# Layer-1 projection on tiles of one node type, gathered and scattered by node number

## The diff under test

The rows of x are sorted by node type into at most 28 tiles of one type each. `dispatch` works out each node's place; `experts_by_tile` scatters the node numbers into a table `nid_d`, loads it, and stores x to `x_d`; `project1` gathers each tile's rows by node number, takes the statistics and scales itself, picks the weights by a register, and scatters Q and the K/V results back by node number; Q is loaded to SBUF at its end. `ln_scales` before `project1` goes. Of the 132 `sort_d` scatters 112 move into the expert tiles and 20 into `finish1`. Tables for the unused places are filled in `sort_edges`.

```diff
-SCAT = (56, 100, 124)
+SCAT = (56, 100, 124, 236)
+T1 = 4
+XT1 = (N + T1 * (P - 1)) // P
@@ sort_edges
+                g.dma_start(k.x_d[NP:].rearrange("(j p) f -> p j f", p=P), bc(zero[:, 0:D].unsqueeze(1), (P, XT1, D))
+                            ).then_inc(s_bared, 16)
...
+                g.dma_start(k.nid_d.rearrange("(j p) f -> p j f", p=P), trash[:, :].unsqueeze(2),
+                            allow_slow_non_contiguous=True).then_inc(s_bared, 16)
@@ experts_by_tile
+                sp.wait_ge(s_ids, 16 * NT)
+                sp.dma_start(k.nid[:, :].unsqueeze(2), k.nid_d[0:XT1 * P].rearrange("(j p) f -> p j f", p=P),
+                             allow_slow_non_contiguous=True).then_inc(s_nid, 16)
...
+                def store_x(g):
+                    sp.wait_ge(s_x, 2 * g + 2)
+                    row = g * GROUP * P
+                    sp.dma_start(k.x_d[row:row + GROUP * P].rearrange("(t p) d -> p t d", p=P),
+                                 k.x[:, g * GROUP:(g + 1) * GROUP, :]).then_inc(s_xst, 16)
...
+                for t in range(NT):
+                    g.indirect_dma_start(k.nid_d, bass.IndirectOffsetOnAxis(tslot_i[:, t:t + 1], 0), ids1[:, t:t + 1], None,
+                                         bounds_check=(XT1 + 1) * P - 1, oob_is_err=True).then_inc(s_ids, 16)
                 for j in range(XT):
                     g.wait_ge(s_yk, j + 1)
                     g.indirect_dma_start(k.y2_d, ...)
+                    for t in range(edge, min(edge + 2, SCAT[3])):
+                        g.indirect_dma_start(k.sort_d, ..., k.gpair[:, t, :], ...).then_inc(s_sorted, 16)
...
-                    for t in range(g * GROUP, (g + 1) * GROUP):
-                        row_stats(k, e, t, s_bn)
@@ project1
-            scatter_edges(k, block, SCAT[2], GT)
+                for b in range(2):
+                    sp.wait_ge(s_qst[b], 16 * (XT1 // 2))
+                sp.dma_start(qres, k.q_d[0:NP].rearrange("(t p) d -> p t d", p=P)).then_inc(s_qin, 16)
...
+                for j in range(AHEAD):
+                    fetch(j)
+                for j in range(XT1):
+                    if j + AHEAD < XT1:
+                        fetch(j + AHEAD)
+                    to = bass.IndirectOffsetOnAxis(k.nid[:, j:j + 1], 0)
+                    g.wait_ge(s_qk, j + 1)
+                    g.indirect_dma_start(k.q_d, to, qs[:, j % 2, :], None, ...).then_inc(s_qst[j % 2], 16)
+                    g.wait_ge(s_od, 4 * (j + 1))
+                    g.wait_ge(s_oa, 4 * (j + 1))
+                    g.indirect_dma_start(kv_to, to, stage[:, j % 2, :, :].rearrange("p r d -> p (r d)"), None,
+                                         ...).then_inc(s_st[j % 2], 16)
...
-                        for m in range(4):
-                            for n in range(T):
-                                for h in range(2):
-                                    ins = pe.matmul(pk[:, m * P:(m + 1) * P],
-                                                    w[:, m // 2, n, h, (m % 2) * P:(m % 2 + 1) * P],
-                                                    xm[:, j, n, h, :], ...)
...
+                    for n in range(3):
+                        for h in range(2):
+                            to = pk[:, n * D:(n + 1) * D] if n < 2 else pq[:, 0:D]
+                            ins = pe.matmul(to, xt[:, j % 2, h, :], w[:, n, bass.ds(kind, 1), h, :].rearrange("p a d -> p (a d)"),
+                                            start=(h == 0), stop=(h == 1))
...
+                    for m in range(4):
+                        ins = pe.transpose(pv[:, m * P:(m + 1) * P], kvs[:, j % 2, m * P:(m + 1) * P], k.ident[:, :])
@@ finish1
+            scatter_edges(k, block, SCAT[3], GT)
@@ build
-                ln_scales(k)
-                project1(k, queries, w, ntype)
+                project1(k, queries, w, of_type)
```

More of the change, by code:

```diff
@@ L141, in setup @@
     k.ag_d = k.dram("ag_d", [GE + 1, 24])
+    k.x_d = k.dram("x_d", [NP + XT1 * P, D])
+    k.q_d = k.dram("q_d", [NP + XT1 * P, D])
+    k.nid_d = k.dram("nid_d", [(XT1 + 1) * P, 1], I32)
     k.gs_d = k.dram("gs_d", [NP, 20])
@@ L441, in _ @@
                             allow_slow_non_contiguous=True).then_inc(s_bared, 16)
-                g.wait_ge(s_bared, 32)
+                g.wait_ge(s_zero, 1)
+                g.dma_start(k.x_d[NP:].rearrange("(j p) f -> p j f", p=P), bc(zero[:, 0:D].unsqueeze(1), (P, XT1, D))
+                            ).then_inc(s_bared, 16)
+                g.dma_start(k.q_d[N:NP], zero[0:NP - N, 0:D]).then_inc(s_bared, 16)
+                for half in range(2):
+                    g.dma_start(k.kvr_d.rearrange("(n r) d -> n (r d)", r=8)[N:NP, half * 8 * D:(half + 1) * 8 * D],
+                                zero[0:NP - N, 0:8 * D]).then_inc(s_bared, 16)
+                g.wait_ge(s_bare, 3)
+                g.dma_start(k.nid_d.rearrange("(j p) f -> p j f", p=P), trash[:, :].unsqueeze(2),
+                            allow_slow_non_contiguous=True).then_inc(s_bared, 16)
+                g.wait_ge(s_bared, 112)
             @block.tensor
@@ L1554, in dispatch @@
         pw, pn = k.ps(c, "pw"), k.ps(c, "pn")
+        tslot_i, ids1, of_type = by_type
+        ntype = k.sb(c, "ntype", [P, NT], I32)
+        kind = k.sb(c, "kind", [P, NT])
+        typ = k.sb(c, "typ", [P, NT, T1])
+        ttot = k.sb(c, "ttot", [P, T1, NT])
+        tgoes = k.sb(c, "tgoes", [P, T1, NT])
+        tupto = k.sb(c, "tupto", [P, T1, NT])
+        tfull_i = k.sb(c, "tfull_i", [P, T1], I32)
+        tfull = k.sb(c, "tfull", [P, T1])
+        tbase = k.sb(c, "tbase", [P, T1])
+        tslot = k.sb(c, "tslot", [P, NT, T1])
+        tplace = k.sb(c, "tplace", [P, NT])
+        tspare = k.sb(c, "tspare", [P, 1])
+        tlater = k.sb(c, "tlater", [1, T1 - 1, 32])
+        tof_f = k.sb(c, "tof_f", [1, 32])
+        ptw, ptn = k.ps(c, "ptw"), k.ps(c, "ptn")
+        s_typ, s_tcnt = k.sem("types_chosen"), k.sem("types_counted")
         s_b, s_v, s_d, s_e, s_const, s_o, s_cnt = [k.sem(x) for x in
@@ L1594, in _ @@
                 pe.matmul(pn[:, 0:NT * E], ones[:, :], rows, start=True, stop=True).then_inc(s_cnt, 1)
+                pe.wait_ge(s_typ, 1)
+                rows = typ[:, :, :].rearrange("p t x -> p (t x)")
+                pe.matmul(ptw[:, 0:NT * T1], before[:, :], rows, start=True, stop=True)
+                pe.matmul(ptn[:, 0:NT * T1], ones[:, :], rows, start=True, stop=True).then_inc(s_tcnt, 1)
             @block.vector
@@ L1660, in _ @@
                 e.sem_inc(s_go, 1)
-def experts_by_tile(k, of_tile, w1, w2, ahead):
+                done(e.tensor_copy(kind[:, :], ntype[:, :]))
+                done(e.tensor_tensor(typ[:, :, :], bc(k.iota[:, 0:T1].unsqueeze(1), (P, NT, T1)),
+                                     bc(kind[:, :].unsqueeze(2), (P, NT, T1)), ALU.is_equal))
+                done(e.tensor_scalar(typ[:, NT - 1, :], typ[:, NT - 1, :], real[:, 0:1], None, ALU.mult))
+                e.sem_inc(s_typ, 1)
+                done(e.memset(tgoes[:, :, :], 1.0))
@@ new lines, in _ @@
+                done(e.memset(tgoes[:, :, 0:1], 0.0))
+                done(e.tensor_scalar(tspare[:, :], k.pcol[:, :], float(XT1 * P), None, ALU.add))
+                done(e.scalar_tensor_tensor(tspare[:, :], real[:, :], 0.0, tspare[:, :], ALU.is_equal, ALU.mult))
+                e.wait_ge(s_tcnt, 1)
+                done(e.tensor_copy(ttot[:, :, :], ptn[:, 0:NT * T1].rearrange("p (t x) -> p x t", x=T1)))
+                done(e.tensor_tensor_scan(flat(tupto), flat(tgoes), flat(ttot), 0.0, ALU.mult, ALU.add))
@@ new lines, in _ @@
+                done(e.tensor_scalar(tfull[:, :], tupto[:, :, NT - 1], float(P - 1), None, ALU.add))
+                done(e.tensor_copy(tfull_i[:, :], tfull[:, :]))
+                done(e.tensor_scalar(tfull_i[:, :], tfull_i[:, :], -P, None, ALU.bitwise_and))
+                done(e.tensor_copy(tfull[:, :], tfull_i[:, :]))
+                done(e.tensor_tensor_scan(tbase[:, :], ones[:, 0:T1], tfull[:, :], 0.0, ALU.mult, ALU.add))
+                done(e.tensor_tensor(tbase[:, :], tbase[:, :], tfull[:, :], ALU.subtract))
@@ new lines, in _ @@
+                done(e.tensor_tensor(tupto[:, :, :], tupto[:, :, :], ttot[:, :, :], ALU.subtract))
+                done(e.tensor_tensor(tupto[:, :, :], tupto[:, :, :], bc(tbase[:, :].unsqueeze(2), (P, T1, NT)), ALU.add))
+                done(e.tensor_tensor(tslot[:, :, :], ptw[:, 0:NT * T1].rearrange("p (t x) -> p t x", x=T1),
+                                     tupto[:, :, :].rearrange("p x t -> p t x"), ALU.add))
+                done(e.tensor_tensor(tslot[:, :, :], typ[:, :, :], tslot[:, :, :], ALU.mult))
@@ new lines, in _ @@
+                done(e.tensor_reduce(tplace[:, :], tslot[:, :, :], AX, ALU.add))
+                done(e.tensor_tensor(tplace[:, NT - 1:NT], tplace[:, NT - 1:NT], tspare[:, :], ALU.add))
+                done(e.tensor_copy(tslot_i[:, :], tplace[:, :]))
```

(230 more changed lines are left out.)

109 lines of the change are left out of this document (29 added, 80 removed).

## The computation

```python
def _typed_matmul(x, W, node_type):
    all_t = jnp.einsum('ni,tio->tno', x, W)
    return all_t[node_type, jnp.arange(x.shape[0])]
k = _typed_matmul(h, k_linears, node_type).reshape(n, N_HEADS, D_K)
q = _typed_matmul(h, q_linears, node_type).reshape(n, N_HEADS, D_K)
v = _typed_matmul(h, v_linears, node_type).reshape(n, N_HEADS, D_K)
q_att = jnp.einsum('nhd,rhde->rnhe', q, relation_att)
v_msg = jnp.einsum('nhd,rhde->rnhe', v, relation_msg)
...
attn_score = jnp.sum(q_att[etype, col_idx] * k[row_idx], axis=-1)
...
x = x + _L1_gnn_ref(_layernorm(x, axis=-1), ...)
```

## Where the time went without the edit

| what | value |
|---|---|
| measured time, median of 3 | 3274.41 us |
| profiled execution, its time | 3268.68 us |
| profiled execution, its span | 3267.0 us |
| granted TensorE clock, mean | 0.869 of full |
| PE / DVE / ACT / POOL busy | 2406.4 / 1896.5 / 1199.7 / 1649.9 us |
| DMA, mean over the span | 145 GB/s, 475.30 MB |
| first and last start of the projection's copies out of PSUM | 1500.7 and 1860.0 us |

### One profiled run, no edit

The page is one execution under the profiler, slowest core; times in us unless marked ns, Lnnn a source line. Parts: engine busy times, 40 slices in busy tenths (PEclk is TensorE's granted clock), DMA queues, the critical chain, the costliest instruction groups (busy, mean ns, idle before and its releaser), DMA issues. The chain is left out here.

```text
span 3267.0 us, 43672 instructions
## 1 busy us (share of the span) xinstructions
PE 2406.4 (74%) x13060; PEld 1903.6 (58%) x13060; DVE 1896.5 (58%) x3808; ACT 1199.7 (37%) x3089; POOL 1649.9 (51%) x1586
## 2 busy tenths in 40 slices
PE   1686888888864178858999878888787979999000
PEld 0564676666643145536777656666665879999000
DVE  7754999999984022243232279999997631111436
ACT  0332566566532033321222255666563023333002
POOL 1046777777654411116720077777772017777332
PEclk9998988888885599988999988989998969999555
DMA  5425888888703231132333487878873022222213
GB/s 168 111 83 185 251 256 245 252 251 246 216 6 124 82 103 49 49 110 104 144 142 141 160 247 244 249 242 248 245 245 101 0 52 72 59 46 47 68 43 136
DMA packets 218123, 475.30 MB, mean 145 GB/s; under 512 B 54325, under 2 KB 102884, under 8 KB 213948
## 3 DMA queue, kind: packets, MB, share of 16 engines
q0 software_dynamic: 95776, 256.51, 26.7%
q1 hardware_dynamic: 122140, 216.27, 19.8%
HBM read 368.67 MB, written 103.95 MB: 145 GB/s over the span
## 5 line engine op out<-in xcount | busy, mean ns | idle before, releaser
L867 POOL DMA_INDIRECT kv<-kvr_d,step_rel x440 | 470.5, 1069 | 344.6 <-POOLq L86 210.8
L867 POOL DMA_INDIRECT kv<-kv_d,step_src x440 | 471.7, 1072 | 144.7 <-issue 143.5
L976 PE MATMUL pm<-kv,pick 128*128 128x264 f32 (+1 forms) x1760 | 522.4, 447 | 4.9 <-issue 3.2
L963 PE MATMUL pq<-acc,hot 128*128 x1760 | 451.8, 403 | 36.3 <-ACT hot L898 23.3
L976 PEld LDWEIGHTS pm<-kv,pick 128*128 128x128 f32 x1760 | 362.7, 216 | 91.6 <-issue 20.3
L963 PEld LDWEIGHTS pq<-acc,hot 128*128 128x128 f32 x1760 | 353.4, 205 | 101.2 <-issue 46.3
L613 POOL DMA_INDIRECT sort_d<-gpair,gplace x256 | 253.6, 991 | 268.7 <-POOLq L86 187.6
L1033 DVE TENSOR_TENSOR prod<-pq,kv 128x1024 f32<-128x1024 f32 x220 | 268.6, 1221 | 70.3 <-DMA kv<-kv_d,step_src 20.6
L2295 POOL DMA_INDIRECT rs<-gs_d,pair x256 | 260.2, 1016 | 83.9 <-issue 83.9
L1051 DVE TENSOR_TENSOR kv<-kv 128x512 f32<-128x512 f32 x440 | 283.6, 686 | 16.0 <-ACT kv L945 14.7
L905 ACT ACTIVATE gap<-iota,step_neg 128x128 f32<-128x128 f32 x880 | 278.5, 390 | 0.0
(11 more groups left out here) (435 smaller groups left out, 3957.1 us busy)
## 6 DMA issues: line engine op xcount, KB each, us to landing
loc<-loc_d SPq DMA_DIRECT2D x220, 256.0 KB, 4.8
kvr_d<-stage SPq DMA_DIRECT2D x25, 2048.0 KB
y_d<-y SPq DMA_DIRECT2D x100, 128.0 KB
ybuf<-y_d SPq DMA_DIRECT2D x5, 2560.0 KB, 9.9
tab<-tab_d SPq DMA_DIRECT2D x336, 32.2 KB
row<-low_d SPq DMA_DIRECT2D x32, 256.0 KB, 3.1
w<-in_W SPq DMA_DIRECT2D x2, 4096.0 KB
xs_d<-bare POOLq DMA_DIRECT2D x1, 7482.0 KB, 33.0
```

Source lines behind the costliest of these rows:

```text
L867: g.indirect_dma_start(kv[:, s % (RG * Q), 0:2 * D], None, kv_d, bass.IndirectOffsetOnAxis(idx_all[:, s:s + 1], 0), bounds_check=last_row, ...
L963: ins = pe.matmul(pq[n % 2][:, r * D:(r + 1) * D], hot[:, n % 2, r * P:(r + 1) * P], flat[:, W0:][:, bass.ds(node[0][n % 4 * 2 + r // 2], ...
L976: ins = pe.matmul(pm[n % 3][:, 0:W], pick[:, m % 2, 2 * i + r, :], kv[:, s, D:D + W], start=(r == 0), stop=(r == 1))
```

## Timing with the edit

The edit saved 3.3% of the run time.

The kernel after the change took 3164.75 us (median of 4 runs, 3161.2 to 3169.7) against 3272.38 us before (4 runs): ratio 0.9674, 95% interval 0.9649 to 0.9699, some 108 us less.

A forecast was written before the change was run, and what follows sets the result against it. The prediction took DMA to become the projection's limit at 10.0 us a tile, in TensorE's place; -92 + 22 + 10 + 10 - 6 + 6 = -50 us gave 3225 us likeliest, 8 in 10 between 3190 and 3265.

The forecast's parts named there:

- TensorE set the pace before: Layer-1 projection: a tile's store every 14.9 us, matmuls 15.1 us together; with one type a tile TensorE needs some 7.7 us.
- the transfers would become the limit: Projection loop after the change: 2.36 MB a tile at 236 GB/s, 10.0 us; 280 us against 372, 92 us gained.
- the 42 us given back: Costs set against the projection loop's gain of 92 us: 22 + 10 + 10 - 6 + 6.
- the strongest way to a slower kernel: Projection's indirect store at 180 GB/s: 13.1 us a tile, 367 us for 28, nothing gained, 3311 us; chance of slower 0.08.
- 22 us at the two ends of the projection: Loading all Q after the last scatter, 14 us; start waiting for gather, statistics and normalising, 8 us more.
- 10 us for the 25 scatters of node numbers: Start of experts stage: 25 scatters at 1.3 us on GpSimd, 32 us, about two thirds hidden by four buffers.
- 10 us for storing x: Storing x again (3.2 MB) and waiting for it, beside the last additions: about 10 us lost.
- 6 off for the scales and statistics that went: The scale stage and the row statistics that go save 6 us.
- 6 us for the fills and slower scatters: Fills of the new tables and slower scatters in a shared queue cost 6 us.

## Afterwards

### Why the prediction was right in direction and wrong in size

The main cause of the measured 108 us is the smaller product. Before, TensorE multiplied each tile by the K, V and Q weights of all four types and set the pace of the projection at 14.9 us a tile, busy 359.6 of 360 us. With one type a tile it needs 7.42 us, and 28 tiles cost 156 us less in the loop than 25 had. When each product of the new kernel was run four times over and nothing else changed, a tile took 14.71 us again and the kernel 3380 us.

- The prediction said that TensorE set the pace before, and that its work would fall to some 7.7 us a tile with 12 pieces for K/V and Q and 16 for the relations. Right: 7.42 us, with PE busy 97% of the loop.
- It then said that the transfers would become the limit, since a store of 2.1 MB moves at about 236 GB/s, 8.9 us, and 2.36 MB a tile would take 10.0 us. **This is the step that failed.** The 236 came from a row of averages over slices of 9 us, and one whole store inside a slice averages 2.1 MB/9 us = 233 GB/s however fast it goes. In slices of 0.65 us the same trace shows a store at 403 GB/s, 5.2 us. After the change the loop moved 305 GB/s on the mean; with each tile stored twice it moved 399 GB/s for 293 us, at 10.75 us for 4.46 MB. So 2.36 MB take some 5.9 us, less than TensorE's work, and the loop came to 7.42 us a tile and not 10.0: it gave 156 us and not 92. These 64 us make up the whole miss of 60. With 403 in place of 236 the prediction's own sum takes TensorE's 7.7 us a tile: 28 tiles are 216 us, 156 less than 372, and with the 42 us given back -114 us in all, near the measured 108.
- It named as the strongest way to a slower kernel an indirect store of 16 KB rows at 180 GB/s. No row had shown such a rate, and nothing of it was seen; indirect scatters carried the 399 GB/s.
- It gave back 22 us at the two ends of the projection, 8 for the gather and statistics in front and 14 for the load of Q behind. Right: 7.3 us and 12.5 us were measured, 20 together.
- It gave back 10 us for the 25 scatters of node numbers ahead of the expert tiles, reckoned from GpSimd's time to issue them (32 us, two thirds hidden). The expert tiles took 17.7 us longer, all of it lost by the fourth tile. The time to issue was right (the 25 took 32 us), but it accounts for only 2.7 us of the 11.3 by which the first result scatter came later. The rest is a cost that the prediction left out: while these 4-byte scatters are in flight, other transfers are slow (row loads of 15.0 us there and not 4.4). Spread over the tiles they cost 59 us more, with GpSimd less than half busy.
- It gave back 10 us for storing x and took 6 off for the scales and statistics that went. Near: 2.2 us in all.
- It gave 6 us for the fills and slower scatters. The edge sort alone got 12.4 us longer. With the largest fill moved away from it the next stage started 6.1 us earlier, but the kernel was no faster beyond the noise; the rest of the 12.4 us stays open.

Set against the sum: the loop gave 156 us and not 92; what was given back was 51 us (20 at the ends of the projection, 31.5 ahead of it) and not 42; the last stages gained 2.7. 156 - 51 + 3 = 108.

### What to carry to other kernels

A GB/s row is an average over its slice: before a peak in it is taken as the speed of a transfer, compare it with bytes of one transfer divided by the slice, and if the two agree, ask again with slices several times shorter than the transfer. When a change makes the engine that sets the pace faster, get the next limit from the time that one transfer really takes, here 5.2 us for the store and some 5.9 for all bytes of a tile, under 7.4 us of TensorE work. Such slack isn't free to the last byte: with 2.88 MB a tile, 7.2 us at the same rate, the loop already lost 0.57 us a tile. And count single-word scatters not only by the time to issue them, but by what they do to other transfers in flight.

### What the runs showed of the hardware

- Scatters of 4 bytes a row slowed the transfers beside them: a load of 129 KB landed in 6.3 us (median) and not 2.1, where 38 scatters of 8 bytes a row in 100 us, more than the 36 of both kinds there, left it at 2.1. Whether size alone makes the difference wasn't tried; the two also go to different tensors.
- Indirect scatters of 16 KB rows, issued by GpSimd at 0.98 us each, kept the DMA at 399 GB/s and a share of 0.97 for 293 us.
- A stage that waited for such transfers was granted less clock too: on the mean 0.81 of the full 2.4 GHz with PE busy 63 of 100 us, against 0.98 with 82 of 100. How much of the 59 us that is can't be told from these runs.
